# Ten packing steps, and the loads of the first four experts' weights, moved from the expert loop into the scatter that precedes it

## The edit

Tiles 0 to 9 of the 39 are packed ahead of the expert loop: SyncE issues their loads before it waits for the scatter, VectorE works through their parts as soon as the biases have been transposed, and TensorE makes their products before its first expert. The loads of weights and second biases of chunks 0 to 3 go out before that wait too; chunks 4 to 139 load theirs as before. The other 29 tiles are spread over the loop at one in 4.75 chunks instead of one in 3.375. What `compact` does to a tile is the same.

```diff
@@ -1393,7 +1393,8 @@
 BC = 26
 STOREB = 22
 MCR = 140
-PACK_AT = [1 + 27 * i // 8 for i in range(len(SPARSE[5]))]
+PRE = 10
+PACK_AT = [1 + 19 * (i - PRE) // 4 for i in range(len(SPARSE[5]))]
 LASTB = {0: 26, 5: 7 + PACE}
 OFFSETS = [dict(Z=1, T=2, L=3, F=4, R=5, M=6, S=7)] + [dict(O=-1, Z=1, T=2, H=3, L=4, F=5, R=6, M=7, S=8)] * 3 + \
     [dict(Z=1, T=2, L=3, F=4, GT=5, G=6, LG=7), dict(Z=1, T=2, L=3, F=4)]
@@ -1930,7 +1931,7 @@
 
         def compaction(c):
 
-            return [(i, c - PACK_AT[i]) for i in range(len(SPARSE[5])) if 0 <= c - PACK_AT[i] <= 5]
+            return [(i, c - PACK_AT[i]) for i in range(PRE, len(SPARSE[5])) if 0 <= c - PACK_AT[i] <= 5]
 
         def rows_needed(k, r):
 
@@ -2125,7 +2126,6 @@
                 sp.wait_ge(s_hn[j], rows_stored(j, 5 * NT))
             sp.wait_ge(s_dq, QN * ND * 4)
             sp.dma_start(tiles(ACC, NT), x2_dram.rearrange("(t p) d -> p t d", p=P)).then_inc(s_acc, 16)
-            sp.wait_ge(s_xsc, 16 * 2 * NT)
             sp.wait_ge(s_route, 3)
             sp.dma_start(B1R, a["L2_gnn_b1"]).then_inc(s_b1, 16)
 
@@ -2137,27 +2137,37 @@
                 rows = ys_dram[c * P:(c + 1) * P, :] if fixed(c) else ys_dram[DS(c * P, P), :]
                 sp.dma_start(rows, YB[j]).then_inc(s_ys[j], 16)
 
-            for g, j, c in chunks(sp):
-                if j == 0:
-                    experts = load_values(sp, ET, c, MB, NE - 1)
-                e = experts[j]
-                if not (fixed(g) and g == 0):
-                    sp.wait_ge(s_et, c - (MB - 1))
-                sp.dma_start(XSB[j], xs_dram[c * P:(c + 1) * P, :] if fixed(c) else xs_dram[DS(c * P, P), :]).then_inc(s_xl[j], 16)
-                if not (fixed(g) and g == 0):
-                    sp.wait_ge(s_yc, c - (MB - 1))
-                    store_outputs(j, c - MB)
+            def load_expert(j, e):
                 sp.dma_start(W1B[j].rearrange("p (k n) -> p k n", k=2),
                              w1_rows[DS(e * D, D), :].rearrange("(k p) n -> p k n", p=P)).then_inc(s_wl[j], 16)
                 sp.dma_start(W2B[j].rearrange("p (k n) -> p k n", k=4),
                              w2_rows[DS(e * HID, HID), :].rearrange("(k p) n -> p k n", p=P)).then_inc(s_wl[j], 16)
                 sp.dma_start(B2B[j], a["L2_gnn_b2"][DS(e, 1), :].broadcast_to((P, D))).then_inc(s_wl[j], 16)
+
+            sp.wait_ge(s_b5, 16)
+            for i in range(2):
+                load_bins(CRAW[i], SPARSE[5][i], i)
+            experts = load_values(sp, ET, 0, MB, NE - 1)
+            for j in range(MB):
+                load_expert(j, experts[j])
+            for i in range(2, PRE):
+                sp.wait_ge(s_cp, 2 * (i - 2) + 1)
+                load_bins(CRAW[i % 2], SPARSE[5][i], i % 2)
+
+            sp.wait_ge(s_xsc, 16 * 2 * NT)
+            for g, j, c in chunks(sp):
+                if j == 0 and c:
+                    experts = load_values(sp, ET, c, MB, NE - 1)
+                if c >= MB:
+                    sp.wait_ge(s_et, c - (MB - 1))
+                sp.dma_start(XSB[j], xs_dram[c * P:(c + 1) * P, :]).then_inc(s_xl[j], 16)
+                if c >= MB:
+                    sp.wait_ge(s_yc, c - (MB - 1))
+                    store_outputs(j, c - MB)
+                    load_expert(j, experts[j])
                 for i, n in compaction(c):
                     if n == 0:
-                        if i == 0:
-                            sp.wait_ge(s_b5, 16)
-                        if i >= 2:
-                            sp.wait_ge(s_cp, 2 * (i - 2) + 1)
+                        sp.wait_ge(s_cp, 2 * (i - 2) + 1)
                         load_bins(CRAW[i % 2], SPARSE[5][i], i % 2)
             for j in range(MB):
                 sp.wait_ge(s_yc, MCR - MB + j + 1)
@@ -2550,6 +2560,8 @@
                                       start=k == 0, stop=k == BC - 1, skip_group_check=True)
                     last.then_inc(s_cpp, 1)
 
+            for i in range(PRE):
+                compact(i, 4)
             expert_transposes(0, 0, 0)
             for g, j, c in chunks(pe):
                 if c < MCR - 1:
@@ -3333,6 +3345,14 @@
             dve.wait_ge(s_b1t, 1)
             v.tensor_copy(COLUMNS, iota[:, :])
             V.link(v.tensor_scalar(LANES, iota[:, :], 1.0, None, ALU.add))
+            for i in range(PRE + 1):
+                if i < PRE:
+                    compact(i, 0)
+                if i:
+                    compact(i - 1, 5)
+                if i < PRE:
+                    compact(i, 1)
+                    compact(i, 2)
             for g, j, c in chunks(dve):
                 for i, n in compaction(c):
                     compact(i, n)
```

## The computation

```python
# third layer, inside _moe_ff: x is 6250 x 256, w1 64 x 256 x 512, w2 64 x 512 x 256
logits = x @ Wg + bg
vals, idx = jax.lax.top_k(logits, TOP_K)
gates = jax.nn.softmax(vals, axis=-1)
...
buf = jnp.zeros((E * CAP + 1, D), x.dtype).at[slot].set(x[tok_s])
h = buf[:E * CAP].reshape(E, CAP, D)
h1 = jax.nn.gelu(jnp.einsum('ecd,edh->ech', h, w1) + b1[:, None, :], approximate=False)
h2 = jnp.einsum('ech,ehd->ecd', h1, w2) + b2[:, None, :]
...
# fourth layer
gathered = edge_val[:, None] * x[edge_col]
e1 = jax.ops.segment_sum(gathered, edge_row, num_segments=N_NODES)
e4 = x - e1 * (learnable_diag + 1.0)
out = e4 @ weight + bias
```

## Where the time went without the edit

| What | Value |
|---|---|
| Median of three runs | 6821.37 us (6820.35 to 6830.89) |
| The profiled execution's own time | 6832.89 us |
| Its span | 6831.2 us |
| Mean granted TensorE clock | 0.893 of full speed |

### Its profile

One profiled execution on the slowest core, in us unless ns is written; L12 is line 12 of the kernel. 1 busy time (PEld: TensorE's weight loads), 2 busy tenths in 40 slices (PEclk: granted clock), 3 DMA queues, 4 the chain that ended last, 5 costly groups with the idle time before them and its releaser, 6 DMA issues.

```text
span 6831.2 us, 102951 instructions
## 1 busy us (share of the span) xinstructions
PE 5286.3 (77%) x36004; PEld 4270.1 (63%) x36004; DVE 3686.5 (54%) x11685; ACT 1767.1 (26%) x4865; POOL 3868.9 (57%) x3737
## 2 busy tenths in 40 slices
PE   5887876688887888868888688981299975888887
PEld 3666764567765777646766577761288853666665
DVE  5766675466764666547777311115177745344443
ACT  3776763111111111112222100000133322222221
POOL 6666666566675777656666566661400032666665
PEclk8999997899998999988999899995699977899998
DMA  5333334666667777776666666661499962333333
GB/s 141 120 122 128 121 125 148 191 192 197 194 194 234 221 224 222 231 224 175 178 181 179 214 185 187 186 177 57 161 322 316 320 193 76 96 98 98 98 98 85
DMA packets 702161, 1180.82 MB, mean 173 GB/s; under 512 B 131306, under 2 KB 510312, under 8 KB 698924
## 3 DMA queue, kind: packets, MB, share of 16 engines
q0 software_dynamic: 212192, 625.22, 32.0%
q1 hardware_dynamic: 489450, 548.94, 25.1%
HBM read 1010.58 MB, written 164.46 MB: 172 GB/s over the span
## 4 chain that ended last, share of the span: by engine, by line
PE 31%; issue 20%; POOL 15%; DVE 12%; another core or an unknown queue 8%; DMA 7%; ACT 6%; SPq 2%; DVEq 0%; ACTq 0%; POOLq 0%
POOL ring L2229 14%; PE PS L2324 10%; PE PS L2300 5%; PE PS L2442 3%; DMA ring<-expert_inputs 3%; PE PS L2303 2%; PE PS L2386 2%; PE PS L2530 2%; PE PS L2539 2%; PE PS L2427 1%; PE PS L2346 1%; DMA pick<-dense_blocks 1%; ACT HH L2716 1%; DMA ring<-planes,REC 1%
## 5 line engine op out<-in xcount | busy, mean ns | idle before, releaser
L2229 POOL DMA_INDIRECT ring<-planes,REC x2088 | 2208.6, 1058 | 1185.6 <-issue 557.8
L2324 PE MATMUL PS<-HH,pick 128*128 128x256 bf16 (+1 forms) x7836 | 1049.1, 281 | 180.0 <-issue 123.9
L2229 POOL DMA_INDIRECT ring<-in_x,REC x738 | 795.0, 1077 | 416.1 <-issue 193.2
L2303 PE MATMUL PS<-ring,pick 128*128 128x256 f32 x2880 | 863.6, 431 | 194.5 <-DMA ring<-table,REC 108.7
L2324 PEld LDWEIGHTS PS<-HH,pick 128*128 128x128 bf16 x7836 | 775.6, 101 | 361.6 <-issue 174.1
L2892 DVE TENSOR_SCALAR pick<-ring,REC 128x128 bf16<-128x128 bf16 x2088 | 417.4, 263 | 1073.7 <-remote 746.4
L2300 PE MATMUL PS<-ring,pick 128*128 128x256 bf16 (+1 forms) x6264 | 863.9, 280 | 116.7 <-DMA ring<-planes,REC 58.8
L2229 POOL DMA_INDIRECT ring<-table,REC x702 | 672.3, 958 | 449.0 <-issue 302.2
L2303 PEld LDWEIGHTS PS<-ring,pick 128*128 128x128 f32 x2880 | 573.1, 212 | 395.3 <-DMA ring<-table,REC 137.4
L2300 PEld LDWEIGHTS PS<-ring,pick 128*128 128x128 bf16 x6264 | 614.7, 100 | 260.5 <-issue 104.5
L2890 DVE TENSOR_SCALAR pick<-iota,REC 128x128 f32<-128x128 f32 x1440 | 414.6, 354 | 577.5 <-remote 290.8
(11 more groups left out here) (350 smaller groups left out, 7830.4 us busy)
## 6 DMA issues: line engine op xcount, KB each, us to landing
HH<-in_L_gnn_w SPq DMA_DIRECT2D x280, 512.0 KB, 5.2
pick<-dense_blocks SPq DMA_DIRECT2D x480, 160.0 KB
ring<-dense_blocks SPq DMA_DIRECT2D x240, 160.0 KB
HH<-planes SPq DMA_DIRECT2D x64, 576.0 KB
ring<-planes,REC POOLq DMA_INDIRECT x2088
dense_blocks<-HH SPq DMA_DIRECT2D x20, 1568.0 KB
planes<-pick SPq DMA_DIRECT2D x147, 192.0 KB
expert_inputs<-VEC SPq DMA_DIRECT2D x41, 512.0 KB
```

Of the source, the lines that this page charges most:

```text
L2229: pool.indirect_dma_start(SLOTB[:, slot, 0:RP] if dense else SLOT[:, slot, 0:D], None, planes[k] if dense else tables[k], bass.IndirectOff ...
L2303: last = mm(bank(j % 2, D), pick[:, slot * P:(slot + 1) * P], SLOT[:, slot, 0:D], start=c == 0, stop=c == WT - 1)
L2324: last = mm(bank(5 + n % 2, w), block, plane(m, t, w), start=t == 0 and m == 0, stop=t == NT - 1 and m == 2, skip_group_check=True)
```

## On the chip

About level: a run takes 0.22% more time than it did.

The changed kernel takes 6842.29 us (median of 26 runs, 6821.78 to 6859.74); 26 runs of the kernel before, on the same chips, have a median of 6825.09 us (6812.81 to 6844.23). The ratio is 1.0022, with a 95% interval of 1.0014 to 1.0031: slower by 15 us, between 10 and 21 (the two medians themselves lie 17.2 us apart). The profiled execution has a span of 6844.4 us.

A forecast was written before the change was run, and what follows sets the result against it. The scatter was taken to stand wholly on the path and the expert loop to be bound by DMA at 0.98. A 44 us stall less 17 us given back made +27 us: 6848 us, range 6828 to 6868.

The forecast's parts named there:

- The mechanism: Under the scatter: VectorE's packing operations stall GpSimd's indirect transfers, as in the first pass, 3.29 us instead of 0.95.
- The size of the hold: In the scatter: packing stalls GpSimd 4.4 us a tile, 44 us for ten, and the loop starts that much later.
- the meeting with the operation of 3.62 us: In the scatter, per tile: GpSimd stalls 3.0 us at packing's longest two-input VectorE operation.
- The 1.4 us for the other operations: In the scatter, per tile: GpSimd's stall from the two operations of 1.61 us and the one of 0.64.
- That the packing fits under the scatter: VectorE under the 124 us scatter: packing keeps it busy 11.3 us a tile, 115 us for ten, so it fits.
- What the change gives back: After the scatter: earlier weights of chunk 4 and fewer record loads in the loop gain 17 us in sum.
- the 13 us: Scatter's end to chunk 4's first weights: early weight sets cut some 28 us to about 15, and later loads follow.
- the 4: In the DMA-bound expert loop: ten fewer loads of records in 104-byte pieces are worth an estimated 4 us.
- The side that was given 0.77: Whole kernel: slower by over 0.2%, chance 0.77, against 0.13 for within 0.2% and 0.10 for faster.
- The way to the other side: In the scatter: it slips between VectorE's operations, loses under 5 us, time 6808 us; faster by over 0.2% had 0.10.

## Looking back

### Why the prediction was right

**The main cause.** Ten tiles were packed by VectorE while GpSimd issued the 98 indirect transfers of the scatter, and VectorE's operations with two inputs in SBUF held GpSimd's instructions up. Per tile three instructions took about 3.4, 1.9 and 1.2 us instead of 0.96; their excess of 37.5 us is the growth of the scatter, from 123.9 to 161.3 us, and the expert loop waits for the scatter's end. With the packing alone moved the kernel took 6854.91 us, 24 us more than before (ratio 1.0035, 1.0022 to 1.0048), and the scatter 160.5 us; with the weight loads alone moved the scatter stayed at 123.9 us and the kernel was 8 us faster (0.9988, 0.9980 to 0.9997). The two add up to 24 - 8 = +16 us, and the change, which moves both, measured +15 (10 to 21).

**The mechanism held, and is now shown.** The prediction took it from one meeting in the first pass (3.29 us for an instruction that alone takes 0.95). Put one by one under the scatter of the old kernel, a bf16 one-hot and an f32 sum with both inputs in SBUF held GpSimd to about 0.8 us after their end, three times out of three each; a copy from PSUM, a sum with one input in PSUM and a reduction of 3.42 us did not hold it at all. So GpSimd is not held because VectorE is busy, but by certain forms of its operations. A sixth form, a fast one-input bf16 operation, held GpSimd too, against expectation. The Trainium skill names these cases on the page "SBUF — State Buffer", section "Who interferes with whom": VectorE instructions with two SBUF inputs contend with a GpSimd instruction that reads SBUF, those in a fast mode that uses two ports contend with GpSimd, and on trn2 a reduction never does. All six forms in the trace agree on which of them hold GpSimd (3.60 to 3.98 and 2.18 us for the three that do, 0.96 to 0.97 for the three that don't); that the one-input operation ran in such a fast mode is inferred from its rate, 3.5 elements a ns against 0.92 for the one-hot.

**The size of the hold was overestimated: 44 us forecast, 37 measured.** I took 3.0 us for the meeting with the operation of 3.62 us. In eight of the ten tiles the GpSimd instruction in flight when that operation starts is not held (it began 0.18 us earlier and took 0.96); the one behind it arrives 1.1 us into the operation and loses 2.4 us. In the first two tiles it arrived after 0.6 and 0.2 us and lost 2.9 and 3.3, so that the mean is 2.5. The eight lie alike, since packing one takes 13.7 us and GpSimd gets through just eight instructions in that time, five free and three held. The 1.4 us for the other operations measured 1.2 (0.95 and 0.27).

**That the packing fits under the scatter came true only because the scatter grew.** The forecast counted VectorE's busy time, 11.3 us a tile and 115 us for ten. In the trace the ten took from 4761.96 to 4904.0 us, 142 us at 13.7 a tile, because VectorE also waited some 2.7 us in most tiles for the products: it took them up about 2.8 us after the last matmul had ended. A scatter that nothing holds takes 123.9 us, so by these numbers the packing would have outlasted it by about 20 us (an estimate: it began 2.6 us after the scatter and took 142).

**What the change gives back was right as a sum, 17 us forecast and 18.3 in the profile, and right by stage, but not by cause.** I forecast 13 us up to the first weights of chunk 4 and 4 us behind them. In the changed kernel these weights went out 14.6 us after the scatter instead of 28.8, which is 14.2 us, and the rest of the loop was 4.1 us shorter. But I put the 13 us on the early weights and the 4 on the ten tiles fewer in the loop, and that is not what each is worth by itself: with the weights alone moved the stage from the scatter to the gathering was 7.9 us shorter, with the packing alone 19.3. With the packing alone the first weights of chunk 4 went out 19.7 us after the scatter and not 28.8. SyncE had by then loaded the biases and read the experts' numbers (before, 5.1 us lay between its first load of rows and its first weights, 4892.38 to 4897.51 us), and issued the first weights of chunk 0 2.0 us after the scatter instead of 8.0; that is 6.0 of those 9.1 us. The remaining 10 of the 19.3 us fall in the rest of the loop. The record loads are small there: their 104-byte packets kept the 16 DMA engines busy for 8.1 us before and 6.1 after. With the weights alone the same point came after 21.1 us, because ScalarE's first activation waited 7.9 us for something that the profile doesn't name, and the products behind it ran at a granted clock of 0.54 instead of 1.00. The two parts do not add up either, 27 us against 18.3 together. So the good sum, as far as it rests on this division, is luck; the profile is one execution of each, and how the rest of the loop shares between DMA and TensorE (each tile also costs some 1.7 us of matmuls) was not tried.

**The forecast time.** The balance was 44 - 17 = +27 us, from a base of 6821.37 us (three runs) to 6848 us. Measured were +15 us by the ratio, +17 by the medians (6842.29 beside 6825.09 us) and +19 by the stages of the profile. The cost was 7 us too high. The forecast time is closer than the forecast difference because the base of 26 runs is 3.7 us higher than that of three. The side that was given 0.77, slower by over 0.2%, was met only just: 0.22%, with 0.14 and 0.31 as bounds. The way to the other side, a scatter that slips between VectorE's operations, did not occur: all ten tiles held GpSimd three times each.

### What to carry to other kernels

A stage in which an engine is idle is not free for that engine when GpSimd's own transfers set its length: look in the trace for an instruction of GpSimd that overlaps a long VectorE operation, and price each meeting by what is left of that operation. The forms that left GpSimd alone here were those with an input from PSUM and the reduction; but no run shows that work made of them can be hidden there. With the packing's two-input operations replaced by reductions the scatter was back at 123.7 us, and yet from its start to the gathering 864.7 us passed, against 782.7 before, since VectorE and TensorE all but stopped. 4.7 MB of loads issued by SyncE did not lengthen the scatter (123.9 us with them and without). Count for the hidden work its whole duration with its waits, and not its busy time (142 us here, against 115). And try the parts of a change by themselves, for here one part was worth 8 us and the other cost 24.

### What the runs showed of the hardware that was not expected

A one-input operation can hold GpSimd as well: bf16, 6272 elements from SBUF to SBUF in 1.79 us, 2.18 us for the GpSimd instruction three times of three. It began 0.27 us before VectorE's and ended 0.12 us after it, where the two-input forms left 0.8 us; VectorE's operation, although it began second, kept its 1.79 us. In 26 short pieces of 128 elements the same kind of operation left GpSimd at 0.96 to 0.99 us in the tile where they met.

In the three kernels in which the packing no longer held GpSimd for long (the large one-hot in 26 one-input pieces, with and without the early weights, and the reductions), TensorE and VectorE almost stopped issuing under the scatter: one matmul in 2.8 us, short VectorE operations 0.7 or 1.4 us apart, and waits of VectorE of 97, 109 and 38.5 us that ended 3.3, 9.2 and 12.0 us after the scatter. Most of each wait came when the tile's last matmul had already ended: 87 of the 97 us, 86 of the 109, 29 of the 38.5. So it is not the slow matmuls that VectorE stood for, but the hand-over of their result. After the scatter, in the same kernels, VectorE took up the products within 0.1 us of the last matmul. In the changed kernel, with its holds, and in the kernel that only moves the packing, there was no such stop, but a small delay of the same place: about 2.8 us from a tile's last matmul to VectorE's next operation, in most tiles. Whether the holds are what prevents the long stop, or the programs differ in something else such as when their instructions are fetched, is not known; no run here tells.
